# A merge gathered in two halves of three pieces instead of six pieces in rings

## The diff under test

The six pieces become two halves of three. For a half, x1 and the states are gathered with one row of 4,608 bytes in place of three of 1,536, except the first half's states of channel half 1, which stay in pieces. The numbers of the long rows are a third of those of the first or last piece. Ahead of the barrier the whole first half of x1 and of the states of channel half 0 is gathered (8 gathers), behind it the rest (24 gathers), with no waits between them. All pieces have their own memory; the low part of a product is written over the product, and x1's high and low parts and the order in which the weights' parts are made move.

```diff
-        x_late, y0_late, y1_late = late[:PIECES - 3], late[PIECES - 3:PIECES - 3 + YRING - 1], late[-YRING:]
+        at_y, HALF_LOAD = at_first + 2 * WEIGHTS, HALF_PIECES * PIECE
+        x_late, y0_late, *y1 = lay(0, [HALF_LOAD] * 4)
+        _, m_w, y0_early, x_early = lay(at_first, [WEIGHTS, WEIGHTS, HALF_LOAD, HALF_LOAD])
...
+        y_low = [[part_at(f"y_low_{ct}_{s}", at, [128, NDIR, HALF_PIECES * TM]) for s, at in enumerate(at_)]
+                 for ct, at_ in enumerate(((at_y, HALF_LOAD), (2 * HALF_LOAD, 3 * HALF_LOAD)))]
...
-            def gather(to, rows, column, arrived):
-                numbers = bass.IndirectOffsetOnAxis(ap=picked[0:to.shape[0], column:column + 1], axis=0)
-                pool.indirect_dma_start(to, None, rows, numbers).then_inc(arrived, 16)
+            def gather(to, of, pieces, column, arrived):
+                rows = of.rearrange("o c (q t) -> (o c q) t", t=pieces * TM)
+                numbers = (picked if pieces == 1 else picked_thirds)[0:to.shape[0], column:column + 1]
+                pool.indirect_dma_start(to, None, rows, bass.IndirectOffsetOnAxis(ap=numbers, axis=0)).then_inc(arrived, 16)
             def gather_states(ct, s):
-                wait(pool, y_split, 2 * NDIR * (s - YRING + 1))
                 for k in range(NDIR):
-                    gather(m_y[ct][s % YRING][:, k, :], rows_h[ct], s * NDIR + k, merge_in[ct][s])
+                    gather(y_half[ct][s][:, k, :], h_d[ct], HALF_PIECES, s * HALF_PIECES * NDIR + k, merge_in[ct][-1 if s else 0])
+            def gather_second(m):
+                for k in range(NDIR):
+                    gather(y_piece(y_half, 1, m, k), h_d[1], 1, m * NDIR + k, merge_in[1][m])
+            def gather_x1(s):
+                for d in range(NDIR):
+                    lowest = (s + 1) * HALF_PIECES - 1 if d % 2 else s * HALF_PIECES
+                    gather(x_half[s][:, d, :], x1_d, HALF_PIECES, (PIECES + lowest) * NDIR + d, merge_x1_in[s])
...
-            gather_first_half(0)
+            gather_x1(0)
+            gather_states(0, 0)
             barrier(pool, 3)
-            gather_states(1, 0)
-            for s in range(1, PIECES):
-                gather_first_half(s)
-                gather_states(1, s)
+            for m in range(HALF_PIECES):
+                gather_second(m)
+            gather_x1(1)
+            gather_states(0, 1)
+            gather_states(1, 1)
             barrier(pool, 4)
...
-            high_x(0)
+            act.copy(c_hi, c_weights).then_inc(c_weight_high, 1)
...
+            act.wait_ge(l1_scanned, len(scans))
+            high_x(0)
             act.wait_ge(merge_weights_in, 16)
             for i in range(2 * NDIR):
                 act.copy(w_hi[:, i, :], m_w[:, i, :]).then_inc(weight_high, 1)
...
-                dve.tensor_tensor(y_lo[m % 2][:, n, :], m_y[ct][m % YRING][:, k, :], y_hi[m % 2][:, n, :].bitcast(F32),
+                dve.tensor_tensor(y_piece(y_low, ct, m, k), y_piece(y_half, ct, m, k), y_hi[m % 2][:, n, :].bitcast(F32),
                                   ALU.subtract).then_inc(y_split, 1)
```

More of the change, by code:

```diff
@@ L99 @@
 TM = LQ // PIECES
-YRING = 3
+HALF_PIECES = PIECES // 2
 K_ID, K_REV, K_GM, K_MEAN, K_EPS, K_ONE = 0, 128, 256, 256 + C, 384 + C, 385 + C
 K_END = K_ONE + 1
-ARENA = 48000
+ARENA = 48640
 IMAGE_PIECES = 6
@@ L171, in vmamba_then_s6 @@
         one_row = sb("one_row", [1, 128])
+        picked_thirds = ctx.enter_context(nc.sbuf_tensor("picked_thirds", [128, 2 * NDIR * PIECES], mybir.dt.uint32))
         dg = sb("dg", [128, 2, 128])
@@ L260, in vmamba_then_s6 @@
         at_first, at_tail = 2 * L, 4 * L + 8 * 128
-        m_w, _, _, *early = lay(at_first, [WEIGHTS] * 3 + [PIECE] * 4)
-        m_w = m_w.rearrange("p (k m) -> p k m", k=8)
[L263 to L266, removed]
@@ L274, in vmamba_then_s6 @@
-        assert at_y_hi + 4 * PIECE <= ARENA and at_y_lo + 4 * PIECE <= at_first
-        c_weights = l_w[:, 3 * LAT:4 * LAT]
-        x_hi, x_lo = (part_at(f"x_{i}", at_first + i * PIECE, [C, NDIR, TM]) for i in range(2))
-        c_hi, c_lo = (part_at(f"c_{i}", at_first + 2 * PIECE + i * LAT, [C, LAT]) for i in range(2))
-        assert 2 * PIECE + 2 * LAT <= WEIGHTS
+        at_y, HALF_LOAD = at_first + 2 * WEIGHTS, HALF_PIECES * PIECE
+        x_late, y0_late, *y1 = lay(0, [HALF_LOAD] * 4)
+        _, m_w, y0_early, x_early = lay(at_first, [WEIGHTS, WEIGHTS, HALF_LOAD, HALF_LOAD])
@@ new lines, in vmamba_then_s6 @@
+        at_c = at_y + 2 * HALF_LOAD
+        _, _, _, m_g, m_p = lay(at_tail, [PIECE, 2 * PIECE, 2 * PIECE, 2 * TM, 2 * TM])
+        at_x_hi, at_y_hi, at_x_lo = at_tail, at_tail + PIECE, at_tail + 5 * PIECE + 4 * TM
+        assert at_c + 2 * LAT <= 4 * L and at_x_lo + PIECE <= ARENA
+        m_w = m_w.rearrange("p (k m) -> p k m", k=8)
+        w_hi, w_lo = (part_at(f"w_{i}", at_first + i * WEIGHTS, [128, 8, 2 * LAT]) for i in range(2))
+        y_half = [[v.rearrange("p (k t) -> p k t", k=NDIR) for v in y] for y in ((y0_early, y0_late), y1)]
@@ new lines, in vmamba_then_s6 @@
+        y_low = [[part_at(f"y_low_{ct}_{s}", at, [128, NDIR, HALF_PIECES * TM]) for s, at in enumerate(at_)]
+                 for ct, at_ in enumerate(((at_y, HALF_LOAD), (2 * HALF_LOAD, 3 * HALF_LOAD)))]
+        y_hi = [part_at(f"y_hi_{q}", at_y_hi + q * 2 * PIECE, [128, 2 * NDIR, TM]) for q in range(2)]
+        m_g, m_p = (v.rearrange("p (j t) -> p j t", j=2) for v in (m_g, m_p))
+        x_half = [v[0:C].rearrange("p (k t) -> p k t", k=NDIR) for v in (x_early, x_late)]
+        x_hi, x_lo = (part_at(f"x_{i}", at, [C, NDIR, TM]) for i, at in enumerate((at_x_hi, at_x_lo)))
@@ new lines, in vmamba_then_s6, with by_ways, x_piece, x_out @@
+        c_weights = l_w[:, 3 * LAT:4 * LAT]
+        c_hi, c_lo = (part_at(f"c_{i}", at_c + i * LAT, [C, LAT]) for i in range(2))
+        def by_ways(v):
+            return v.rearrange("p (e o) t -> p e o t", o=2)
+        def x_piece(m):
+            m, v, last = m % HALF_PIECES, x_half[m // HALF_PIECES], 2 * HALF_PIECES - 1
+            return v.rearrange("p (e o) (u t) -> p e (o u) t", o=2, t=TM)[:, :, m:last - m + 1:last - 2 * m, :]
+        def x_out(m):
+            return x_half[m // HALF_PIECES][:, 0, m % HALF_PIECES * TM:(m % HALF_PIECES + 1) * TM]
@@ L282, in vmamba_then_s6, with y_piece @@
+        def y_piece(of, ct, m, k):
+            return of[ct][m // HALF_PIECES][:, k, m % HALF_PIECES * TM:(m % HALF_PIECES + 1) * TM]
         bank = [ctx.enter_context(nc.psum_tensor(f"bank{i}", [128, T], F32)) for i in range(8)]
@@ L405, in vmamba_then_s6 @@
         x1_split = sem("x1_split")
-        merge_in = [[sem(f"merge_in_{ct}_{p}") for p in range(PIECES)] for ct in range(NPASS)]
-        merge_x1_in = [sem(f"merge_x1_in_{p}") for p in range(PIECES)]
+        thirds = sem("thirds")
+        merge_in = [[sem(f"merge_in_{ct}_{p}") for p in range((2, 4)[ct])] for ct in range(NPASS)]
+        merge_x1_in = [sem(f"merge_x1_in_{p}") for p in range(2)]
         merge_c_psum = sem("merge_c_psum")
@@ L690, in _ @@
                 sp.wait_ge(merge_out, m + 1)
-                sp.dma_start(out[0, :, m * TM:(m + 1) * TM], m_x[m][:, 0, :]).then_inc(out_stored, 16)
+                sp.dma_start(out[0, :, m * TM:(m + 1) * TM], x_out(m)).then_inc(out_stored, 16)
             barrier(sp, 4)
@@ L763, in _ @@
                     .then_inc(x1_columns_copied, 1)
-            rows_h = [of.rearrange("d m (q t) -> (d m q) t", t=TM) for of in h_d]
-            rows_x = x1_d.rearrange("o c (q t) -> (o c q) t", t=TM)
-            def gather(to, rows, column, arrived):
-                numbers = bass.IndirectOffsetOnAxis(ap=picked[0:to.shape[0], column:column + 1], axis=0)
-                pool.indirect_dma_start(to, None, rows, numbers).then_inc(arrived, 16)
+            def gather(to, of, pieces, column, arrived):
+                rows = of.rearrange("o c (q t) -> (o c q) t", t=pieces * TM)
+                numbers = (picked if pieces == 1 else picked_thirds)[0:to.shape[0], column:column + 1]
+                pool.indirect_dma_start(to, None, rows, bass.IndirectOffsetOnAxis(ap=numbers, axis=0)).then_inc(arrived, 16)
             def gather_states(ct, s):
-                wait(pool, y_split, 2 * NDIR * (s - YRING + 1))
                 for k in range(NDIR):
-                    gather(m_y[ct][s % YRING][:, k, :], rows_h[ct], s * NDIR + k, merge_in[ct][s])
+                    gather(y_half[ct][s][:, k, :], h_d[ct], HALF_PIECES, s * HALF_PIECES * NDIR + k, merge_in[ct][-1 if s else 0])
[6 more added lines that the diff above has]
+                    gather(x_half[s][:, d, :], x1_d, HALF_PIECES, (PIECES + lowest) * NDIR + d, merge_x1_in[s])
             pool.wait_ge(l1_scanned, first_half)
@@ L784, in _ @@
             pool.wait_ge(x1_stored, 16)
[L786 to L789, removed]
-            gather_first_half(0)
-            barrier(pool, 3)
-            gather_states(1, 0)
-            for s in range(1, PIECES):
-                gather_first_half(s)
```

(33 more changed lines are left out.)

## The program it belongs to

```python
s1 = x.transpose(0, 2, 3, 1).reshape(B, Hh * Ww, C)      # x after layer 0 and a group norm
s2 = x.transpose(0, 3, 2, 1).reshape(B, Ww * Hh, C)
s3, s4 = s1[:, ::-1, :], s2[:, ::-1, :]
# _s6: u, Bm, Cm, delta are linear in x; A = exp(-softplus(delta)); h = scan(A, (1 - A) * Bm * u)
#      y = Cm * h; return y @ yw.T + yb                  # 256 channels
y_cat = jnp.concatenate([y1, y2, y3, y4], axis=-1)       # _s6 of s1..s4
y_merged = _linear(y_cat, mw, mb)
gate = jax.nn.sigmoid(_linear(y_cat, gw, gb))
out = _linear(y_merged * gate, ow, ob)
```

## The kernel as it stood

| | |
|---|---|
| time, median of 3 runs | 2917.52 us (2905.22 to 2918.73) |
| the profiled execution: time, span of its slowest core | 2918.61 us, 2916.8 us (core 1) |
| spans of cores 0 to 3 | 2897.5, 2916.8, 2895.5, 2909.0 us |
| spans of cores 4 to 7 | 2854.6, 2862.4, 2868.5, 2854.6 us |
| mean granted clock, die 0 and die 1 | 0.947, 0.954 |
| core 1: PE, DVE, ACT, POOL busy | 78%, 89%, 81%, 79% |
| core 1: bytes of the software DMA queue (the gathers) | 12.98 MB in 72 gathers |

### One profiled run, no edit

One profiled execution on the slowest core, in us unless ns is written; L12 is line 12 of the kernel. 1 busy time (PEld: TensorE's weight loads), 2 busy tenths in 40 slices (PEclk: granted clock), 3 DMA queues, 4 the chain that ended last, 5 costly groups with the idle time before them and its releaser, 6 DMA issues.

```text
span 2916.8 us, 43001 instructions; the slowest of 8 cores (2854.6 to 2916.8 us)
## 1 busy us (share of the span) xinstructions
PE 2282.0 (78%) x13462; PEld 1645.0 (56%) x13462; DVE 2605.7 (89%) x2482; ACT 2366.3 (81%) x3890; POOL 2306.6 (79%) x925
## 2 busy tenths in 40 slices
PE   5968788888888888888888888788786678871379
PEld 1726666666666666666666666566565534430279
DVE  5929999999999999999999999999999855999434
ACT  3449999999999999999999999999998744588322
POOL 2319999999999999999999999999999733301430
PEclk9989999999999999999999999999999977965589
DMA  3331111211111111111111111111111186446420
GB/s 88 109 104 48 45 59 41 63 56 48 59 52 52 59 43 56 49 59 52 57 50 59 41 59 48 49 59 48 48 48 37 55 218 166 141 173 244 146 74 11
DMA packets 86073, 216.55 MB, mean 74 GB/s; under 512 B 13964, under 2 KB 18966, under 8 KB 85239
## 3 DMA queue, kind: packets, MB, share of 16 engines
q1 hardware_dynamic: 80820, 200.36, 21.8%
q0 software_dynamic: 4224, 12.98, 1.6%
q10 hardware_dynamic: 804, 0.46, 0.1%
HBM read 137.04 MB, written 76.71 MB: 73 GB/s over the span
## 4 chain that ended last, share of the span: by engine, by line
ACT 13%; PE 11%; issue 9%; DVE 9%; POOL 9%; another core or an unknown queue 2%; DMA 2%; SPq 1%; DVEq 0%; ACTq 0%; POOLq 0%
POOL arena L736 8%; ACT bank L917 5%; ACT arena L927 4%; DVE arena L1187 3%; PE bank L1514 3%; PE bank L1664 3%; DVE arena L1275 2%; PE bank L1509 2%; ACT arena L1033 1%; PE bank L1630 1%; DMA arena<-yb_d 1%; DVE arena L1175 1%; PE bank L1649 1%; DVE arena L1254 1%
## 5 line engine op out<-in xcount | busy, mean ns | idle before, releaser
L1187 DVE TENSOR_TENSOR_SCAN arena<-bank,carry,arena 128x512 f32<-128x512 f32 x1728 | 2046.2, 1262 | 14.7 <-ACT bank L917 6.7
L736 POOL TENSOR_TENSOR arena<-arena 128x1536 f32<-128x1536 f32 x576 | 1969.9, 3461 | 0.0
L1514 PE MATMUL bank<-cst,arena 128*128 128x128 f32 x10512 | 1352.8, 278 | 359.1 <-DVE arena L1187 178.2
L1514 PEld LDWEIGHTS bank<-cst,arena 128*128 128x128 f32 x10512 | 1168.5, 142 | 774.3 <-DVE arena L1187 580.4
L917 ACT ACTIVATE bank<-arena,aneg 128x512 f32<-128x512 f32 x1728 | 1200.2, 695 | 109.4 <-DVE arena L1187 104.7
L927 ACT ACTIVATE arena<-bank,cct 128x384 f32<-128x384 f32 x1152 | 652.5, 566 | 6.7 <-PE bank L1514 5.7
L1509 PE MATMUL bank<-arena,cst 128*128 128x512 f32 x648 | 334.2, 599 | 4.8 <-ACT arena L899 4.8
L715 POOL TENSOR_TENSOR arena<-arena 128x1024 f32<-128x1024 f32 x54 | 128.4, 2377 | 60.2 <-DVE arena L1175 60.2
L1275 DVE TENSOR_TENSOR_SCAN arena<-arena 128x768 f32<-128x768 f32 x88 | 155.5, 1809 | 6.9 <-DMA h_d<-arena 2.8
L1630 PE MATMUL bank<-arena 96*128 96x384 f32 x288 | 129.8, 613 | 35.0 <-DVE arena L1258 33.1
L1033 ACT COPY arena<-arena 128x1536 f32<-128x1536 f32 x48 | 132.8, 2826 | 5.4 <-DVE arena L1275 5.2
(11 more groups left out here) (140 smaller groups left out, 1669.9 us busy)
## 6 DMA issues: line engine op xcount, KB each, us to landing
arena<-bc_d SPq DMA_DIRECT2D x144, 512.0 KB, 3.8
h_d<-arena SPq DMA_DIRECT2D x96, 384.0 KB, 2.4
arena<-u_d SPq DMA_DIRECT2D x36, 256.0 KB, 3.5
z_d<-arena SPq DMA_DIRECT2D x18, 256.0 KB, 2.1
u_d<-arena SPq DMA_DIRECT2D x4, 1152.0 KB, 6.6
arena<-u_d SPq DMA_DIRECT2D x36, 128.0 KB, 3.8
yf_d<-arena SPq DMA_DIRECT2D x18, 256.0 KB, 4.1
yb_d<-arena SPq DMA_DIRECT2D x18, 256.0 KB, 4.2
```

What stands on the lines that cost most here:

```text
L736: pool.tensor_tensor(dbu[:, g % DBU_RING, ks, :], du[:, c % 2, ks, :], b, ALU.mult).then_inc(dBu_ready, 1)
L1187: dve.tensor_tensor_scan(h[:, g % H_RING, k, :], DA[k % 2][:, :], dbu[:, g % DBU_RING, k, :], carry[:, n, k:k + 1], ALU.mult, ALU.add).the ...
L1514: return pe.matmul(to, of, ident, start=first, stop=True, is_transpose=True, skip_group_check=True)
```

## Measured

Run time went down by 0.79%.

The changed kernel takes 2889.73 us (median of 4 runs, 2885.54 to 2895.83) against 2914.45 us (4 runs) before: a ratio of 0.9921, 95% interval 0.9904 to 0.9939, about 23 us less. The profiled execution took 2895.83 us; its slowest core is now core 0, with 2894.0 us.

What follows compares the result with a forecast made beforehand. The prediction took gather-burst stalls in the slowest core's merge as the bound: 2917.5 - 25 (first stall) - 10 (second) + 2 (early gathers) = 2884 us, 2861 to 2916 in 8 of 10 cases.

Steps and rivals of the forecast that it cites:

- The extra time of the first die's merge: Merge behind the third barrier: core 1 takes 192 us, core 4 142; the 50 us between are two stalls of core 1.
- It follows the number of gathers, not the bytes: Merge: stalls follow the gather burst at 1.2 us each; gathers behind the barrier fall from 64 to 24, bytes 11.6 to 8.8 MB.
- The rival that the bytes in the queue set the stall: Merge: 8.8 MB would hold the engines to about 2789; with early gathers delaying scans by 10 us, time near 2925 us.
- The first stall: Core 1's merge, 43.34 us from 2739.85: the burst is issued to about 2754, stalls end near 2758, 25 us go.
- The second stall: Core 1's merge, 9.93 us from 2810.27: has no batch left to cause it, so 10 us go.
- The early gathers: Ahead of the barrier: first-half gathers grow from 1.4 to 4.1 MB beside the scans' stores; 0 to 5 us lost.
- The engines lack instructions: Merge, first die alone: the burst of gathers was taken to starve the other engines of their instructions.

## Afterwards

### Why the prediction held, and which terms missed

The forecast was 2884 us, 2861 to 2916, faster with 0.77; measured were 2889.7 us, 24.7 us less than the median before. The main cause is that the batch of indirect gathers which GpSimd issues in one go behind the barrier fell from 44 gathers, 54.5 us, to 24 gathers, 31.6 us: on core 1 of the first die such a batch had held the merge up by 46 us and now does by 23. By steps:

- **The extra time of the first die's merge comes from the burst of gathers.** Held, and shown. Before, cores 0 to 3 needed 193 to 202 us from the end of the scans to their end, cores 4 to 7 154 us. (The prediction set the slowest core against one without a stall and had 50 us between them; with both read to their last VectorE operation it is 47.) With the 24 late gathers of the changed kernel cut into batches of 8, 4, 4, 4 and 4, cores 0 and 1 needed 154 and 156 us; with the same rows transferred by SyncE, 152 us, though the transfer engines were full.
- **It follows the number of gathers, not the bytes.** Held against the bytes. With the same 8.8 MB in 48 gathers the kernel took 2924.2 us, no less than before, and cores 0 to 3 again needed 194 to 201 us. The rival that the bytes in the queue set the stall, 2925 us for the change, falls with the measured 2889.7 and with this run. (That this run's time is near the rival's number is chance: there the number of gathers had been doubled. The rival reckoned with 8.1 MB in the batch of 44 before; the trace has 7.87.) Nor is it the packets of the transfers: core 0 had 2,368 with 24 gathers and 2,880 with 48. And the number alone does not do it, as the same 24 gathers in short batches show. No run separates the number of gathers in a batch from the number of their rows or from the time that GpSimd issues without a break.
- **The first stall shrinks by 25 us, to end 4 us after the last gather.** Held in size (23 us), not in when the stall ends. TensorE's work sets the pace of the merge, so its first matmul of the out projection (L1672 before, L1688 after) tells what the first burst cost. Before, it came 93.5 us behind the scans on core 1 and 47.1 to 47.6 us on cores 4 to 7: a cost of 46 us. After, it came at 68.4 us against 45.2 on three of cores 4 to 7: 23 us. That is 23 us less. VectorE's own longest stop fell by less, from 43.4 to 25.8 us on core 1 (after the change 24.2 on core 0, 21.5 on core 3; 10.1, 4.5 and 5.3 in a row on core 2). The burst took 31.6 us instead of 29, and VectorE went on 7.2 us after the last gather's end on core 0, not 4. Between the last issue and the restart the transfer engines still carried the long rows, at 324 GB/s and a share of 0.98 from 2760 to 2765 us; before they had been half empty all along.
- **The second stall, 10 us, goes with the second batch.** It went, but this term was mis-sized most: it had cost 1.3 us. VectorE of core 1 did stand 9.92 us, up to 2820.19, during and after the second batch of 12 gathers (2802.03 to 2817.38), but TensorE worked on. The stretches of that core before the change (window, length, busy us of PE, PEld, DVE, ACT, POOL with counts, granted clock, share of the DMA engines, GB/s):

```profile
2805.00:2815.00 10.00, 10.00 (x56) 9.37 (x55) 2.87 (x5) 1.51 (x3) 8.12 (x8) 1.00 0.53 148
2815.00:2825.00 10.00, 9.65 (x52) 8.58 (x51) 4.81 (x10) 2.25 (x5) 1.84 (x2) 1.00 0.16 47
```

  and TensorE's projections of two pieces on either side of it (timeline: start us, us, engine, line, operation):

```profile
2808.92 1.45 PE L1672 MATMUL bank<-arena,owt 128*96 128x384 f32 x4
...
2832.41 1.45 PE L1672 MATMUL bank<-arena,owt 128*96 128x384 f32 x4
```

  They start 23.49 us apart, where undisturbed pieces take 22.21 us. On cores 0, 2 and 3 the same piece lost 0.0 to 1.2 us. The prediction had taken a wait of VectorE for lost time without asking whether TensorE stood too.
- **The early gathers cost 0 to 5 us, 2 in the sum.** Mis-sized: 5 to 6 us on every core (61.0 to 61.9 instead of 55.9 us on die 0). With only piece 0 gathered ahead of the barrier, in short rows, and pieces 1 and 2 behind it, the scans' part was back at 56.0 us, but 40 gathers then stood behind the barrier and the kernel took 2908.9 us.
- **The engines lack instructions.** Not shown, only argued. VectorE stood 22 us with all its inputs there, and TensorE started one matmul in 2 to 3 us with no wait shown (the prediction had one every 2.43 us, but that is the pause; with the matmul's 0.48 us it is one in 2.9 us). Against instruction blocks as the missing thing speaks core 0 before the change, where a block of queue q8 came between 2734 and 2735 us (DMA queues of that microsecond)

```profile
q8 instruction: 1, 0.02, 8.2%
```

  and the stall of 39.65 us began at 2736.56 all the same. One more instruction block, of queue q14, came between 2746 and 2747 us and none from 2748 to 2793 us, and yet VectorE went on at 2776.21. The Trainium skill, SBUF — State Buffer, section "SBUF: two separate sides", says that on the engine side only VectorE and GpSimd share a port, and that TensorE waits for no other engine there. By that rule such a lock could stop VectorE but not the matmuls, and here TensorE drips too; so that lock is not the whole of it. What is held up stays open, and so does why only on the first die. Cores 0 to 3 work on batch 0 and cores 4 to 7 on batch 1 in every run, so even that it is the die and not the data is not shown.

What the sum missed, then: 9 us too much for the second stall, 2 us too much for the first, and 4 us too little for the early gathers. One gain was not forecast: the merge became about 2 us shorter up to the first out projection on three of the four cores without a stall, 1 us of it because the barrier comes 8.4 us behind the last scan instead of 9.4. From its first early gather to its end core 1 gained 23 + 1 + 2 - 6 = 20 us, where the sum took off 33. That the time came within 6 us of the forecast is in part luck: the median before is 2914.45 us in the comparison, 3 less than the sum began with, and core 1 reached its first early gather 4 us earlier in the profiled execution after than in the one before. Such a shift is no larger than the spread among cores, which reach that point between 2644.7 and 2662.0 us.

### What to carry to other kernels

When a stage is slow on some cores and not on others, compare the stage core by core before looking for its bottleneck: the difference is the stall. Then price a stall on the engine that sets the pace: of two stops of VectorE, 43.4 and 9.9 us, the first cost the merge 46 us and the second 1.3, because TensorE had stopped in the one and not in the other. Count the indirect gathers that GpSimd issues in one go while other engines have work; long rows help by making them fewer, but a few waits between them took the stall away with no byte less to move (154 and 156 us for the merge instead of 174 and 175). And what is moved ahead of a barrier must be paid for there: three times the bytes beside the scans' stores cost 5 to 6 us on all cores, those without a stall too.

### What the runs showed of the hardware

- A burst of GpSimd gathers, one each 1.2 us, slows TensorE and VectorE of cores 0 to 3 and leaves cores 4 to 7 alone: 7 matmuls in 20 us on core 1 with 48 gathers in the burst, 114 in 20 us on core 5 of the changed kernel. VectorE's stop set in 14 to 24 us after the first gather of the burst and ended 4 to 9 us after the last one (cores 0 to 3 before, cores 0, 1 and 3 after). On core 2 after the change VectorE did one operation at 2747.07 and one at 2752.22, inside the burst; TensorE's drip ended there 5 us after the last gather.
- A later batch of 12 gathers, 15 us long, stopped VectorE of core 1 for 9.9 us, from 8 us after its first gather to 3 us after its last, while TensorE stayed busy.
- The length of a burst goes with the loss on die 0: from the end of the scans to the end of the core 170 to 175 us with 31 us of gathers, 184 to 194 with 50 us, 194 to 201 with 60 us, 154 and 156 us in batches of at most 10 us (cores 0 and 1), 152 us with none.
- A gather of 4,608-byte rows is issued as fast as one of 1,536 bytes (0.94 against 0.95 us on GpSimd, spaced 1.25 us).
